# Gated slot attention and a feed-forward block on eight cores: the heads' output transposed by DMA, Wo's product at the end of the step

**Trace summary.** How to read it: one execution, slowest core, us unless ns; L and a number is a source line. 1 busy time by engine, 2 the same in 40 slices (tenths; PEclk the granted TensorE clock), 3 DMA queues, 4 the chain that set the end, 5 groups by cost and what they waited for, 6 DMA issues and landing times.

```text
span 1526.0 us, 25321 instructions; the slowest of 8 cores (1517.5 to 1526.0 us)
## 1 busy us (share of the span) xinstructions
PE 1482.5 (97%) x8240; PEld 713.5 (47%) x8240; DVE 691.4 (45%) x1357; ACT 565.0 (37%) x1095; POOL 519.2 (34%) x817
## 2 busy tenths in 40 slices
PE   5999998999999999999999999999999999999997
PEld 2454554555555554444444444444444444444443
DVE  0155443444454446662562552543642642733632
ACT  1565555555655555630230330320320421411310
POOL 2056665665666666642202202103102102003012
PEclk9999999999999999999999999999999999999998
DMA  9936769655757578797003013022021031031001
GB/s 151 150 78 122 127 123 124 153 112 129 131 120 140 113 128 144 159 234 231 27 6 120 15 36 103 0 68 71 1 70 69 1 84 55 1 97 70 15 28 56
DMA packets 105549, 139.63 MB, mean 92 GB/s; under 512 B 72878, under 2 KB 77004, under 8 KB 103500
## 3 DMA queue, kind: packets, MB, share of 16 engines
q1 hardware_dynamic: 92748, 95.54, 24.7%
q0 software_dynamic: 12672, 42.47, 17.1%
HBM read 114.89 MB, written 50.36 MB: 108 GB/s over the span
## 4 chain that ended last, share of the span: by engine, by line
PE 88%; DVE 3%; DMA 3%; issue 2%; POOL 1%; SPq 1%; ACT 1%; DVEq 0%; POOLq 0%; ACTq 0%
PE ps L497 28%; PE ps L678 26%; PE ps L472 12%; PE ps L517 7%; PE ps L488 5%; PE ps L662 2%; DMA xc<-xt 2%; PE ps L480 1%; PE ps L455 1%; DVE otm L735 1%; PE ps L624 1%; PE ps L670 1%; SPq L273 1%; PE ps L502 1%; PE ps L540 1%
## 5 line engine op out<-in xcount | busy, mean ns | idle before, releaser
L497 PE MATMUL ps<-x1t,w 128*128 128x512 bf16 x2048 | 446.1, 379 | 1.5 <-DVE uu L720 1.4
L497 PEld LDWEIGHTS ps<-x1t,w 128*128 128x128 bf16 x2048 | 199.5, 98 | 240.9 <-issue 2.8
L917 ACT ACTIVATE sn<-ps,fwork 128x512 bf16<-128x512 f32 x256 | 175.8, 687 | 250.8 <-PE ps L497 236.7
L720 DVE SCALAR_TENSOR_TENSOR uu<-sn,fwork,ps 128x512 bf16<-128x512 bf16 x256 | 190.9, 746 | 121.3 <-ACT sn L917 121.3
L435 POOL TENSOR_TENSOR small<-small 128x1 f32<-128x1 f32 x31 | 6.0, 193 | 645.1 <-DVE yp L841 645.1
L678 PE MATMUL ps<-w,acl 128*128 128x512 bf16 x928 | 205.0, 379 | 0.0
L678 PE MATMUL ps<-w,ach 128*128 128x512 bf16 x928 | 205.0, 379 | 0.0
L1021 ACT ACTIVATE junky<-yp 128x1024 bf16<-128x1024 f32 x31 | 32.8, 1057 | 406.3 <-DVE yp L841 393.4
L841 DVE SCALAR_TENSOR_TENSOR yp<-ps,xr 128x512 f32<-128x512 f32 x64 | 41.7, 689 | 257.1 <-PE ps L678 229.1
L678 PEld LDWEIGHTS ps<-w,ach 128*128 128x128 bf16 x928 | 90.9, 98 | 109.4
L678 PEld LDWEIGHTS ps<-w,acl 128*128 128x128 bf16 x928 | 90.8, 98 | 109.5
(11 more groups left out here) (130 smaller groups left out, 1578.1 us busy)
## 6 DMA issues: line engine op xcount, KB each, us to landing
xres<-x SPq DMA_DIRECT2D x32, 512.0 KB, 8.8
x1f_scr<-x1f SPq DMA_DIRECT2D x32, 512.0 KB, 3.8
xr<-x1f_scr SPq DMA_DIRECT2D x32, 512.0 KB, 3.4
y<-yp SPq DMA_DIRECT2D x31, 512.0 KB, 3.3
xc<-xt POOLq DMA_DIRECT2D x8, 1024.0 KB, 9.7
x1b_scr<-x1f POOLq DMA_DIRECT2D x32, 256.0 KB, 6.7
w2b_scr<-w POOLq DMA_DIRECT2D x16, 512.0 KB, 9.2
w<-w POOLq DMA_DIRECT2D x16, 512.0 KB, 13.0
```

What stands on the lines that cost most here:

```text
L497: k = mm(out[:], w1[f // 8][:, f % 8, dc, :], x1t[:, dc, :], start=dc == 0, stop=dc == 7)
L720: v.scalar_tensor_tensor(uu[m % 2][:], sn[m % 2][:], CC[:, f:f + 1], ps[bank[n]][:], ALU.mult, ALU.add).then_inc(S["dv_u"], 1)
L917: act(sn[m % 2][:], src[:], AF.Sin, scale=0.1, bias=BS[:, f:f + 1]).then_inc(S["ac_fill"], 1)
```

**Timings so far.**

| what | value |
|---|---|
| time, median of 3 | 1530.38 us (1528.29 to 1532.3) |
| profiled execution's own time | 1527.64 us |
| span of the slowest core | 1526.0 us (the cores: 1517.5 to 1526.0) |
| granted clock of TensorE, by core | 0.996 to 0.998 |
| TensorE busy | 1482.5 us, 97% |
| VectorE, ScalarE, GpSimd busy | 691.4, 565.0, 519.2 us |
| chain that ended last | PE 88%, DVE 3%, DMA 3%, issue 2%, POOL 1% |

**Reference program.**

```python
# x: [16, 2048, 1024], D = 1024, H = 4 heads, K = V = 256, M = 64 slots, D_FF = 4096
def attn(x):
    q = silu(x @ Wq); k = silu(x @ Wk); v = x @ Wv           # [b, t, 4, 256]
    f = log_sigmoid(x @ Wf) / 8.0; s = 1.0 - exp(f)          # [b, t, 4, 64]
    def step(carry, inp):                                    # over t
        hk, hv = carry
        hk = hk * exp(f_t)[:, :, None, :] + k_t[..., :, None] * s_t[..., None, :]
        p = softmax(einsum('bhk,bhkm->bhm', q_t / 16, hk))
        hv = hv * exp(f_t)[..., :, None] + s_t[..., :, None] * v_t[..., None, :]
        return (hk, hv), einsum('bhm,bhmv->bhv', p, hv)
    o = scan(step)
    o = o * rsqrt(mean(o * o, axis=-1) + 1e-5) * g_norm_w     # per head
    return o.reshape(b, t, 1024) @ Wo
def ffn(x):
    h = x @ W1 + b1
    imag = w_imag * sin(theta + 0.1 * h)
    h = h + (cos(theta) * w_real + sin(theta) * w_imag) * imag * 0.1
    return relu(h) @ W2 + b2
x1 = layernorm(x + attn(x)); y = layernorm(x1 + ffn(x1))
```

**Patch.** Eight TensorE transposes per unit and the VectorE copy behind them are replaced by one DMA transpose from otm to ofm, issued by SyncE. Wo's product of unit u - 1 moves from the middle of step u to its end, so the residual of unit u - 2 is done early in step u, and x1 of unit u - 2 follows on GpSimd in step u. VectorE normalises unit u - 1 after the maximum is subtracted from the logits, also in steps where it was earlier, and GpSimd's work is reordered: the carried states come first in its step, then the norm of x1, then the next unit's gates. The product of the gates' running sum moves ahead of the transposes of p. The first chunk's x1t is transposed in four pieces of 128 tokens instead of one of 512, the later loads of x and the load of Wo are split into four and eight pieces, and some products of the first feed-forward chunk take other PSUM banks.

```diff
@@ plan
-            return qk if u % 4 == 3 else [qk[0], ("v", u + 1, 1), qk[1], qk[2]]
+            return [qk[0], ("v", u + 1, 1), qk[1], qk[2]]
...
+    bank[idx[("w1", 0, 17)]], bank[idx[("w1", 0, 13)]] = 4, 5
+    for f, b in ((12, 0), (16, 1), (14, 0), (15, 1)):
+        bank[idx[("w1", 0, f)]] = b
@@ SyncE
+            def out_transpose(u):
+                e.wait_ge(S["dv_on"], 4 * u + 4)
+                if u >= 1:
+                    e.wait_ge(S["pe_A"], u)
+                e.dma_start(out=ofm[:], in_=otm[:].rearrange("p r h f -> p (r h f)"), transpose=True
+                            ).then_inc(S["d_oT"], 16)
...
             for u in range(NU):
-                if KD <= u + 2 < NU and has_update(u + 2):
-                    key_transpose(u + 2)
                 if u >= 2:
                     e.wait_ge(S["dv_res"], 2 * (u - 1))
                 e.dma_start(out=xres[u % 2][:], in_=x_h.ap()[u * 128:(u + 1) * 128, :]
                             ).then_inc(S["d_xres%d" % (u % 2)], 16)
+                if u >= 1:
+                    out_transpose(u - 1)
+                if KD <= u + 2 < NU and has_update(u + 2):
+                    key_transpose(u + 2)
                 if u + 1 < NU and has_update(u + 1):
                     decay(u + 1)
...
+                if u >= 2:
+                    store_x1(u - 2)
+                if 5 <= u < 9:
+                    i = u - 5
+                    e.wait_ge(S["d_sxb"], 16 * (i + 1))
+                    e.dma_start(out=x1t[:, :, i * 128:(i + 1) * 128], in_=x1b_h.ap()[i * 128:(i + 1) * 128, :],
+                                transpose=True).then_inc(S["d_x1t"], 16)
@@ GpSimd
+                if u >= 2:
+                    x1_stats(u - 2)
+                    x1_norm(u - 2)
+                if u + 1 < NU:
+                    gate_P(u + 1)
...
-                if u >= 1:
-                    x1_stats(u - 1)
-                    x1_norm(u - 1)
@@ TensorE
-            def out_transpose(u):
-                e.wait_ge(S["dv_on"], 4 * u + 4)
-                for i in range(8):
-                    k = tr(psb[2][:, i * 128:(i + 1) * 128], otm[:, i // 4, i // 2 % 2, (i % 2) * 128:(i % 2) * 128 + 128],
-                           i == 0, i == 7)
-                k.then_inc(S["pe_oT"], 1)
-
             def out_product(u):
-                e.wait_ge(S["dv_oTe"], u + 1)
+                e.wait_ge(S["d_oT"], 16 * (u + 1))
...
-                if u >= 1:
-                    out_transpose(u - 1)
...
-                if u >= 1:
-                    if has_update(u):
-                        e.wait_ge(S["dv_hv"], updates_before(u) + 1)
-                    out_product(u - 1)
-                if u + 1 < NU:
-                    gates(u + 1)
...
                 if m[2] is not None:
                     product(m[2])
-            for f in range(18, 22):
+
+                if u >= 1:
+                    if has_update(u):
+                        e.wait_ge(S["dv_hkT"], updates_before(u) + 1)
+                        e.wait_ge(S["dv_hv"], updates_before(u) + 1)
+                    elif u + 1 < NU:
+                        e.wait_ge(S["dv_res"], 2 * (u - 1))
+                    else:
+                        e.wait_ge(S["dv_u"], w1_no(0, 13) + 1)
+                    out_product(u - 1)
@@ VectorE
+                if u >= 2:
+                    residual(u - 2, 0)
+                    residual(u - 2, 1)
...
-                if u >= 4:
-                    normalise_out(u - 1)
...
-                if 1 <= u < 4:
-                    normalise_out(u - 1)
                 for it in tails[1]:
                     w1_tail(*it[1:])
+                if u >= 1:
+                    normalise_out(u - 1)
...
-                if u >= 1:
-                    evict_oT(u - 1)
...
-                if u >= 1:
-                    residual(u - 1)
```

More of the change, by code:

```diff
@@ L156, in mids @@
         if u < NU - 4:
-            return [("z", u + 1), ("v", u + 1, 0),
-                    ("v", u + 1, 1) if u % 4 == 3 else qk_item(u // 4 + 1, 4 * (u % 4) + 3)]
+            return [("z", u + 1), ("v", u + 1, 0), qk_item(u // 4 + 1, 4 * (u % 4) + 3)]
         if u + 1 < NU:
@@ L202, in build_program @@
             "d_w1_0 d_w1_1 d_w1_2 d_w1_3 d_w1_4 d_w1_5 d_w1_6 d_w1_7 "
[1 row of a table removed]
-            "pe_fill pe_S pe_kT pe_L pe_D pe_oT pe_T pe_A pe_G pe_W pe_O pe_y "
-            "dv_ang dv_th dv_g dv_Sm dv_kt dv_on dv_Lb dv_mx dv_sub dv_hkT dv_hv dv_p2 dv_Z dv_oTe "
[1 row of a table added]
+            "pe_fill pe_S pe_kT pe_L pe_D pe_T pe_A pe_G pe_W pe_O pe_y "
+            "dv_ang dv_th dv_g dv_Sm dv_kt dv_on dv_Lb dv_mx dv_sub dv_hkT dv_hv dv_p2 dv_Z "
             "dv_PP dv_Wm dv_res dv_u dv_act dv_y dv_yn "
@@ L256, in key_transpose, with store_x1 @@
                             transpose=True).then_inc(S["d_kT%d" % (u % 4)], 16)
+            def out_transpose(u):
[4 more added lines that the diff above has]
+                            ).then_inc(S["d_oT"], 16)
+            def store_x1(u):
+                e.wait_ge(S["po_x1f"], u + 1)
+                e.dma_start(out=x1f_h.ap()[u * 128:(u + 1) * 128, :], in_=x1f[:]).then_inc(S["d_sxf"], 16)
             decay(0)
             for u in range(NU):
-                if KD <= u + 2 < NU and has_update(u + 2):
-                    key_transpose(u + 2)
                 if u >= 2:
@@ L265, in _ @@
                             ).then_inc(S["d_xres%d" % (u % 2)], 16)
+                if u >= 1:
+                    out_transpose(u - 1)
+                if KD <= u + 2 < NU and has_update(u + 2):
+                    key_transpose(u + 2)
                 if u + 1 < NU and has_update(u + 1):
                     decay(u + 1)
-                if u >= 1:
[L269 to L279, removed]
+                if u == NU - 1:
+                    e.wait_ge(S["d_w2c"], 16 * 16)
+                    e.wait_ge(S["pe_fill"], idx[("v", NU - 1, 1)] + 1)
+                    e.dma_start(out=w2[0][:], in_=w2b_h.ap()[:, 0:8, :]).then_inc(S["d_w2_0"], 16)
+                    e.wait_ge(S["pe_L"], NU)
+                    e.dma_start(out=w2[1][:], in_=w2b_h.ap()[:, 8:16, :]).then_inc(S["d_w2_1"], 16)
+                if u >= 2:
[5 more added lines that the diff above has]
+                                transpose=True).then_inc(S["d_x1t"], 16)
+            out_transpose(NU - 1)
+            store_x1(NU - 2)
             e.wait_ge(S["pe_A"], NU)
@@ L285, in _ @@
             e.dma_start(out=b2r[:], in_=b2_h.ap().broadcast_to([128, D])).then_inc(S["d_b2"], 16)
[L286 to L287 removed]
+            store_x1(NU - 1)
             e.wait_ge(S["d_sxf"], 16 * NU)
@@ L320, in load_x @@
             def load_x(c):
-                e.dma_start(out=xc[c % 2][:], in_=xt_h.ap()[c]).then_inc(S["d_x%d" % (c % 2)], 16)
+                n = 1 if c < 2 else 4
+                for i in range(n):
+                    dc = slice(i * 8 // n, (i + 1) * 8 // n)
+                    e.dma_start(out=xc[c % 2][:, dc], in_=xt_h.ap()[c, :, dc]).then_inc(S["d_x%d" % (c % 2)], 16)
             load_x(0)
@@ L331, in _ @@
                 e.dma_start(out=wv[:, i], in_=wv_h.ap()[:, i]).then_inc(S["d_wv%d" % i], 16)
-            e.dma_start(out=wo[:], in_=wo_h.ap()).then_inc(S["d_wo"], 16)
+            for i in range(8):
+                e.dma_start(out=wo[:, i], in_=wo_h.ap()[:, i]).then_inc(S["d_wo"], 16)
             def gate_P(u):
@@ L401, in _ @@
                     e.tensor_copy(hkb[:], hkc[:].rearrange("p h a m -> p (h a) m")).then_inc(S["po_hkb"], 1)
+                    e.wait_ge(S["dv_hv"], n + 1)
+                    e.wait_ge(S["d_ebc%d" % (u % 2)], 16 * eb_uses[u])
+                    e.tensor_tensor(hvb[(u + 1) % 2][:], hvt[:], ebc[u % 2][:].rearrange("p (r a) -> p r a", a=1)
+                                    .broadcast_to([128, 2, 256]), ALU.mult).then_inc(S["po_hvb"], 1)
+                e.wait_ge(S["dv_Z"], u + 1)
+                e.tensor_tensor(sml[:, 36:40], sml[:, 4:8], sml[:, 4:8], ALU.mult).then_inc(S["po_zz"], 1)
+                e.wait_ge(S["po_zz"], 2 * u + 1)
+                e.tensor_scalar(sml[:, 8:12], sml[:, 36:40], 256.0 * EPS, 0.0, ALU.mult, ALU.add).then_inc(S["po_zz"], 1)
+                if u >= 2:
[3 more added lines that the diff above has]
+                    gate_P(u + 1)
                 e.wait_ge(S["po_zz"], 2 * u + 2)
@@ L413, in _ @@
                     load_x(u // 4 + 2)
-                if has_update(u):
[L415 to L419, removed]
-                if u >= 1:
-                    x1_stats(u - 1)
-                    x1_norm(u - 1)
+            x1_stats(NU - 2)
+            x1_norm(NU - 2)
             x1_stats(NU - 1)
@@ L469, in product @@
                     if kind == "k" and f == 0:
-                        e.wait_ge(S["d_x%d" % (c % 2)], 16 * (c // 2 + 1))
+                        e.wait_ge(S["d_x%d" % (c % 2)], 16 + 64 * (c // 2))
                     for dc in range(8):
@@ L492, in product @@
                     if f == 0:
```

(97 more changed lines are left out.)

13 lines of the change are left out of this document (1 added, 12 removed), and 2 rows, old and new, of the table sems.

**Estimate beforehand.** The prediction took TensorE to bound the stage that the change touches. Its terms, 14 + 3 - 9, meant about 8 to 9 us less than 1530.4: 1521.5 us forecast, range 1508 to 1537.

**Outcome.** The edit hardly moved the run time (+0.37%).

The changed kernel takes 1534.8 us against 1530.38 us, a ratio of 1.0037 (95% interval 1.0023 to 1.0051). Its profiled execution took 1536.27 us, with a span of 1534.7 us on the slowest core; the cores lie between 1515.7 and 1534.7 us, and their granted clock between 0.990 and 0.997.

A forecast was written before the change was run, and what follows sets the result against it.

The forecast's parts named there:

- TensorE gains 0.45 us per step: Removing eight TensorE transposes from each step was to give back 0.45 us, so 14 us over 32 steps.
- The wait for the key state goes: TensorE's longest wait in the stage, 4.5 us for the carried key state, should go; with other small waits, 3 us gained.
- A landing taken as a time counted from the issue: Landings were expected like key transposes': 6.2 to 11.2 us in the stage's middle, 7.1 to 16.3 in its last steps.
- 8.2 us of room for it in a step: Slack for the DMA transpose: output normalised 6.3 us after the step's first product, Wo's product reached at 14.5 us.
- 9 us for all the waits: Total loss expected from DMA transposes landing late: a few middle steps overshoot and the last four or five lose time.
- One or two each: The last four or five steps, which are longer, were each to lose about one or two microseconds to late landings.
- The strongest way to slower: Second transpose per step raises landings to 10 us or more; TensorE waits 1.5 us every step; about 1550 us; slower 0.20.
- The 0.65 busy: How busy the prediction took the queue to be already, before a second transpose per step was added to it.

**Why the prediction was wrong.**

The forecast was 1521.5 us and faster; the time is 1534.8 us, inside the range of 1508 to 1537 but on the other side of 1530.38.

**Main cause.** The DMA transposes save TensorE 0.44 us in a middle step, but in the steps that load x or W1 they land only behind those loads, too late for Wo's product, and the wait also lowers TensorE's clock. In the last step of the slowest core TensorE waited 6.92 us for the transpose and then ran Wo's product in 5.64 us, partly at half clock, in place of 3.62 us. By the median of the cores of the profiled executions, steps 4 to 25 gain 6.2 us, while steps 0 to 3 lose 5.9 and the stretch from the last step to the end loses 8.7 (887.0 to 895.7 us). With that one transpose of the last step put back on TensorE the kernel took 1531.37 us, and the last stretch 890.7 us; with eleven put back, those of the steps that had waited, it took 1529.3 us. The new order of the step adds a smaller loss, about 3 us in steps 0 to 3: with all transposes on TensorE in the new order these steps took 64.7 us against 61.8.

**TensorE gains 0.45 us per step: right.** An undisturbed middle step went from 18.45 to 18.01 us. Over the 22 steps 4 to 25 that is 9.7 us; 6.2 of them were left (402.15 against 408.35 us).

**The wait for the key state goes, because GpSimd makes that state before its long norm: right that it goes, by luck of another edit.** In the kernel before, on its slowest core:

```profile
231.43 12.85 SPq L273 DMA_TRANSPOSE x1t<-x1b_scr  x1
244.37 5.01 SPq L255 DMA_TRANSPOSE ktm<-kf  x1
254.44 0.33 SPq L245 DMA_DIRECT2D eblr<-ebl_scr  x1
...
263.63 1.26 POOL L398 TENSOR_TENSOR hkc<-hkt,eblr 128x512 f32<-128x512 f32 x1 [9.17 <-DMA eblr<-ebl_scr]
...
265.78 0.58 PE L556 MATMUL ps<-hkb,qf 128*128 128x64 bf16 x8 [4.52 <-POOL hkb L401]
```

GpSimd was done with its norm and stood idle for 9.17 us. It waited for the row of decays, `eblr`, whose load SyncE issued late, after the transpose of 512 tokens for the feed-forward stage and a key transpose had held it for 17.9 us. The same wait stands on cores 0 and 3 (3.2 and 3.4 us). The change makes that transpose in four pieces, which held SyncE for 1.4 to 3.1 us each. No run made the pieces alone, so this is read from the rows.

**A landing taken as a time counted from the issue, 8.2 us of room for it in a step, and 9 us for all the waits: the step that failed first.** The prediction took landings of 6 to 16 us as belonging to the transpose and compared them with one room for all steps. In middle steps without a load of x the room was enough: 18.01 us on most of them. But a transpose issued with earlier DMAs under way landed behind the last of them in 238 of 238 cases, 1.0 us behind in the median. In every fourth step that is a load of x: issued 6.0 us after the step's first product on the slowest core, the transposes of steps 7, 11 and 15 landed after 11.1, 9.9 and 10.2 us, and these steps took 20.73, 19.55 and 19.87 us. The last step makes nothing for a next one, and its norm stands behind products' tails on VectorE: from the issue to the end of TensorE's other work only 5.7 us remained, the last load of W1 landed at 659.1 us and the transpose at 660.0, 12.5 us after its issue. "One or two each" for the last steps was 3.1 to 6.9 us in the last one. The first steps were left out of the sum: step 3 took 23.58 us on the slowest core (17.88 before), with 3.52 us of waiting. In total TensorE waited 15.5 us for `ofm` on the median core and 21.6 on the slowest, where 9 was summed.

**No term for the clock.** After these waits the granted clock fell: 0.94 in 640 to 660 us and 0.89 in 660 to 680 us. Wo's product at 5.64 and 5.85 us in place of 3.62 is 2.0 and 2.2 us lost, more than half as much as the 3.52 us wait itself in step 3. On the core with the shortest wait in step 3 (2.3 us) the clock of 125 to 160 us stayed at 1.00 and the whole step took 20.10 us. With the last step's transpose on TensorE, a wait of 2.28 us was followed by the slower matmuls on seven cores and not on the eighth. The Trainium skill, "TensorE: Matmul & The Clock Gate", section "What's actually happening", describes a gate that passes half of the pulses after idleness, 1.2 in place of 2.4 GHz; the rows agree in kind, with 16 matmuls at 5.6 to 5.9 us partly at the lower level.

**The new order was taken as free: the other step that failed, and the smaller one.** The prediction counted only that GpSimd's reorder and the missing copy help. The changed kernel has two new waits in steps 0 to 3, alike on all cores: 3.4 us of the key transposes of the first steps for the residual that frees their bank, and 3.4 us for the masked weights. With every transpose on TensorE in the new order the kernel took 1538.35 us, 8.0 us more than before. There steps 0 to 3 took 64.7 against 61.8 us, a middle step 18.70 against 18.45, steps 26 to 30 took 99.2 against 96.4 and the last stretch 890.5 against 887.0. Beyond steps 0 to 3, what the rows show is TensorE's transposes waiting for the norm, which now stands behind the residual and the logits: 0.25 us in a middle step, 1.5 to 2.1 us in steps 28 to 31. The changed kernel has no transpose there to wait, and a later place for TensorE's was not tried, so the 8.0 us are no measure of what the order cost it. Moving the norm ahead of the logits was no remedy: 1547.45 us with TensorE's transposes and 1557.99 us with the DMA's, as ScalarE's eviction of the gates then came late in nearly every step. The residual at the head of the step fills the time in which the norm once ran. The residual was not moved back alone, so its share is argued from the order of the rows and not shown.

**The strongest way to slower named a general rise of the landings to 10 us or more, and 1.5 us of waiting in every step.** That did not come: the median landing is 6.7 us. The loss sits in a few steps. The 0.65 busy that it spoke of is the share of the 16 DMA engines and not of one queue.

**What stretches the landings is read from the rows and not yet shown by a run.** Holding back W2's two loads of 2 MB each left the landing at 11.9 us on the slowest core and the time at 1534.35 us, so these are not it. Issuing the last step's transpose 3.9 us earlier in the step, with the norm ahead of the logits, left its landing behind the last load of W1, 22.5 us after the step's first product against 21.9. The loads of W1, and those of x in every fourth step, were moved in no run. The Trainium skill, "DMA: Bandwidth & Descriptors", section "Rules for kernel authors", says that DMAs issued by SP, ACT and GpSimd share the same 16 DMA engines and interleave; the engines were 0.93 busy in the last step. Sharing alone would let a small transfer land ahead of a larger one issued earlier, and plain copies did so, but no transpose did.

**What to carry to other kernels.**

When work moves from a saturated engine to a DMA transpose, ask in each kind of step, the first and last ones above all, which DMAs are under way when it is issued and when the last of them lands. Here the transpose landed behind it, so to issue it earlier, behind the same loads, won nothing. Add to each wait the half clock that can follow it. Test the new order with the old mechanism first, and at more than one place in the step: here it took 1538.35 us, 8.0 more than before, but a part of that was the place given to the old transposes.

**What the runs showed of the hardware.**

A transpose of 256 KB by DMA took 6.7 us from issue to landing in the median on the slowest core, where the plain store of 512 KB took 3.4 us; both are SyncE's.

```profile
ofm<-otm SPq DMA_TRANSPOSE x32, 6.7
...
x1f_scr<-x1f SPq DMA_DIRECT2D x32, 512.0 KB, 3.4
```

The transpose itself is not slow: the 18 of 256 that were issued with no other DMA of their core under way landed after 3.2 to 3.5 us. The 238 others all landed behind the last DMA issued before them, whichever engine had issued it. Plain copies do not keep to this: of those that SyncE issued between 100 and 640 us with others under way, 24 of 628 in the changed kernel, and 178 of 574 with the norm moved ahead of the logits, landed before the last of the earlier ones.

Each transpose adds 1,056 packets under 512 B: putting one back on TensorE took away 1,056 (107,166 to 106,110), putting back all 32 took away 33,792 (to 73,374). A transpose issued right behind another holds SyncE: the issue of a key transpose took 3.5 us in the median and up to 6.6 us, while a lone one took 1.5 us in the kernel before. The transpose of 512 tokens in the kernel before held SyncE for 8.8 to 14.2 us over the cores. And the eight cores, with the same program, differ in landings enough to set the result: the cores that waited 9.5 and 10.5 us for `ofm` had spans of 1515.7 and 1518.7 us, below every core but one of the kernel before.
